# Decay rows by transpose, neighbouring X/U moves interleaved, GpSimd convolutions and holds placed anew in an eight-core attention and experts kernel

## What was changed

The decay rows were the product of an identity with the gate columns, made on GpSimd and spread by a 128x512 matmul with ones; now four transposes of a broadcast gate column write the rows. U64 of one pair and X64 of the next, and the same of 128, can be issued as one piece that alternates between the two (XU64.0, XU128.0, XU64.2, XU128.2). GpSimd gets a piece (hold) that waits until an inversion has ended; the last tap of its convolutions moves from ScalarE to it. Slab 1 is loaded ahead of the table, and TensorE waits for the table only at the first decay rows. The norm step has three operations in place of four, and the eight small powers of key sizes become two. VectorE can take put, W, vt, ms and y pieces that ScalarE had. All five lists are written anew (ScalarE's is left out here); z5, z6 and z7 now stand ahead of X32.0 in TensorE's.

```diff
-FIRST_SLABS = 6
+BEFORE_TABLE, LATE_AFTER = 2, 12
...
 PE_ORDER = words(
-    "kq0@0 kq1@1 bc0@2 kq2@3 bc1@7 kq3@5 bc2@6 kq4@4 bc3@0 ss0@2 gq0@1 kq5@5 ss1@3 kq6@7 ss2@6 kq7@2 z0@4 gq1@3 "
-    "bc4@1 gq2@6 ss3@7 v0@0 gq3@4 ss4@5 bc5@1 z1@3 ss5@7 gq4@2 ss6@5 bc6@6 v1@0 z2@1 gq5@3 ss7@4 z3@7 gq6@2 z4@6 "
-    "v2@5 bc7@1 v3@7 vt0@0 X32.0@6 gq7@1 U32.0@3 v4@6 X32.1@2 X64.0@4 v5@3 U64.0@2 U32.1@4 v6@5 X64.1@0 v7@1 "
-    "U64.1@2 T64.0@4 z5@0 X128.0@7 T64.1@2 vt1@4 U128.0@0 X128.1@7 vt2@2 W0@4 U128.1@0 W1@7 vt3@2 O0@4 W2@0 O1@7 "
-    "X32.2@6 W3@2 O2@4 U32.2@0 X32.3@7 O3@6 y0@2 vt4@3 U32.3@0 X64.2@4 o0@7 U64.2@6 vt5@2 X64.3@0 z6@4 T64.2@5 "
-    "U64.3@0 z7@6 X128.2@1 y1@0 vt6@5 U128.2@3 T64.3@1 y2@0 vt7@4 W4@3 X128.3@2 O4@1 W5@3 o1 U128.3@0 o2 W6@5 O5@1 "
-    "W7@2 y3@4 O6@3 y4@0 O7@6 o3 y5@5 o4 y6@1 o5 y7@2 o6 o7")
+    "kq0@0 kq1@1 kq2@2 bc0@3 bc1@4 kq3@5 kq4@7 ss0@6 v0@2 gq0@0 bc2@3 z0@1 kq5@6 bc3@4 kq6@3 ss1@2 ss2@5 kq7@0 "
+    "gq1@7 z1@2 bc4@5 z2@0 ss3@6 gq2@7 ss4@1 ss5@4 v1@6 gq3@7 gq4@1 v2@2 bc5@3 ss6@4 gq5@5 z3@7 z4@3 z5@1 bc6@0 "
+    "z6@4 bc7@7 z7@5 ss7@3 vt0@1 gq6@6 v3@4 X32.0@1 X32.1@5 U32.0@0 gq7@1 U32.1@3 X64.0@2 v4@7 XU64.0@5 v5@0 vt1@3 "
+    "U64.1@2 T64.0@6 v6@5 T64.1@4 X128.0@1 v7@2 XU128.0@6 vt2@3 vt3@1 W0@7 U128.1@4 W1@6 O0@3 W2@7 W3@4 O1@1 O2@6 "
+    "O3@3 X32.2@7 X32.3@4 U32.2@1 U32.3@7 y0@4 X64.2@6 vt4@1 y1@3 XU64.2@4 o0@7 T64.2@6 U64.3@4 o1 X128.2@0 T64.3@3 "
+    "y2@6 vt5@4 XU128.2@0 o2 W4@3 U128.3@6 vt6@5 O4@1 W5@0 vt7@4 W6@2 O5@3 y3@6 W7@5 O6@1 y4@0 O7@4 o3 y5@2 o4 y6@3 "
+    "o5 y7@5 o6 o7")
...
 DVE_ORDER = words(
-    "mset0 beta0 ck0 scan0 ck1 ck2 scan1 scan2 norm0 ck4 norm1 bp0 norm2 scan3 ck5 scan4 bp1 norm3 ck7 norm4 bp2 "
-    "scan5 bp3 norm5 bp4 scan6 norm6 inv0.0 inv1.0 inv2.0 inv3.0 inv4.0 inv5.0 inv6.0 inv7.0 inv8.0 inv9.0 scan7 "
-    "bp5 bp6 norm7 U32.0 cv2 bp7 U32.1 cv3 inv0.1 inv1.1 inv2.1 inv3.1 inv4.1 inv5.1 inv6.1 inv7.1 inv8.1 inv9.1 "
-    "cv4 O0 O1 cv5 U32.2 O2 O3 U32.3 cv6 cv7 O4 O5 sx4 O6 O7 sx5 sx6 sx7")
+    "mset0 ck0 scan0 ck1 beta0 norm0 scan1 scan2 ck3 bp0 ck4 norm1 norm2 ck5 bp1 scan3 norm3 bp2 norm4 ck6 norm5 "
+    "scan4 bp3 scan5 bp4 norm6 bp5 inv0.0 inv1.0 inv2.0 inv3.0 inv4.0 inv5.0 inv6.0 inv7.0 inv8.0 inv9.0 scan6 "
+    "norm7 scan7 U32.0 U32.1 bp6 cv3 bp7 put1 cv4 inv0.1 inv1.1 inv2.1 inv3.1 inv4.1 inv5.1 inv6.1 inv7.1 inv8.1 O0 "
+    "inv9.1 O1 ms1 O2 U32.2 O3 U32.3 cv5 ms2 put3 cv6 vt4 cv7 W4 vt6 O4 ms4 W6 O5 ms5 O6 ms6 O7 sx6 y5 y6")
 POOL_ORDER = words(
-    "rhs0 rhs1 rhs2 rhs3 ck3 diag0 rhs4 rhs5 kn0 diag1 ck6 diag2 rhs6 diag3 kn1 diag4 rhs7 ext0 ext1 kn2 cv0 diag5 "
-    "diag6 kn3 cv1 diag7 ext2 ext3 sc0 sx0 kn4 sc1 sx1 kn5 kn6 kn7 sc2 sx2 sc3 sc4 sx3 sc5 sc6 sc7")
+    "ck2 diag0 cv0 diag1 diag2 ck7 diag3 kn0 diag4 ext0 diag5 ext1 cv1 diag6 hold0 ext2 diag7 cv2 ext3 qs0 sc0 sx0 "
+    "sc1 sx1 sc2 sx2 kn1 sc3 sx3 hold1 sc4 sx4 sc5 sx5 sc6 sc7 sx7")
...
+for (_kind, _n), _b in list(BANK_OF.items()):
+    if _kind in FUSED:
+        BANK_OF["U" + _kind[2:], _n] = BANK_OF["X" + _kind[2:], _n + 1] = _b
...
-NORM = 4
+NORM = 3
...
-        ring.load(sp, 0)
+        for n in range(BEFORE_TABLE):
+            ring.load(sp, n)
         sp.dma_start(const[:], t["table"]).then_inc(table_loaded, 16)
-        for n in range(1, FIRST_SLABS):
+        for n in range(BEFORE_TABLE, LATE_AFTER):
             ring.load(sp, n)
         mix.load(sp, t)
         sp.dma_start(acc[:], t["x"]).then_inc(acc_loaded, 16)
-        for n in range(FIRST_SLABS, ATT_SLABS + RING):
+        for n in range(LATE_AFTER, ATT_SLABS + RING):
             ring.load(sp, n)
...
+        def blocks(n, width):
+
+            for g in range(n * CG, n * CG + CG):
+                for p in range(PG):
+                    at = ((g % CG) * PG + p) * width
+                    yield g, g % BG, p, slice(at, at + width)
+
+        def x64(out, g, s, p, cols, r):
+            return mm(out[r + 32:r + 64, cols], Bm[r:r + 32, g, p, r + 32:r + 64], Td[r:r + 32, s, p, :], start=True, stop=True)
+
+        def u64(out, g, s, p, cols, r):
+            return mm(out[r:r + 32, cols], X[r + 32:r + 64, s, p, 0:32], Ud[r + 32:r + 64, s, p, :], start=True, stop=True)
+
+        def x128(out, g, s, p, cols):
+            return mm(out[64:P, cols], Bm[0:64, g, p, 64:P], T64[:, s, p, :], start=True, stop=True)
+
+        def u128(out, g, s, p, cols):
+            return mm(out[0:64, cols], X[64:P, s, p, 0:64], U[64:P, s, p, 64:P], start=True, stop=True)
+
...
+        def solve_two(step, n):
+
+            width = int(step[2:]) // 2
+            solve_ready("U" + step[2:], n)
+            solve_ready("X" + step[2:], n + 1)
+            out = free_bank(step, n)
+            for a, b in zip(blocks(n, width), blocks(n + 1, width)):
+                if step == "XU64":
+                    for r in (0, 64):
+                        last_u = u64(out, *a, r)
+                        last_x = x64(out, *b, r)
+                else:
+                    last_u = u128(out, *a)
+                    last_x = x128(out, *b)
+            last_u.then_inc(step_mm["U" + step[2:]], 1)
+            last_x.then_inc(step_mm["X" + step[2:]], 1)
+
...
         def spread(g):
 
-            pe.wait_ge(rows_done, g + 1)
+            if g == 0:
+                pe.wait_ge(table_loaded, 16)
+            pe.wait_ge(gate_step, GATE_STEPS + 1)
             out = free_bank("bc", g)
-            mm(out[:], ones[:], rows(g), start=True, stop=True).then_inc(spread_done, 1)
+            for p in range(PG):
+                j = g * PG + p
+                last = tr(out[:, p * S:p * S + S], gate[1][:, j:j + 1].to_broadcast([P, P]), ident)
+            last.then_inc(spread_done, 1)
...
-        pe.wait_ge(table_loaded, 16)
-        pe.wait_ge(consts_set, 4)
...
-                f(raw[:, at % NRAW].rearrange("p a n -> p (a n)"), out[:], ACT.Copy)
-            for a in range(TILES):
-                last = f(convolved(x, g)[:, a, :], out[:, a * S:a * S + S], ACT.Copy,
-                         scale=convw[:, x, g, a, TAPS - 1:TAPS])
+                last = f(raw[:, at % NRAW].rearrange("p a n -> p (a n)"), out[:], ACT.Copy)
+            else:
+                for a in range(TILES):
+                    last = f(convolved(x, g)[:, a, :], out[:, a * S:a * S + S], ACT.Copy,
+                             scale=convw[:, x, g, a, TAPS - 1:TAPS])
...
         def norm(g):
 
             dve.wait_ge(ss_done, g + 1)
-            heads = slice(g * HG, g * HG + HG)
             out = ps("ss", g)
-            v.tensor_scalar(kk[:, heads], out[:, 0:HG], L2_EPS, None, ALU.add).then_inc(norm_step, 1)
-            v.tensor_scalar(qq[:, heads], out[:, HG:2 * HG], L2_EPS, P * RMS_EPS, ALU.add, ALU.mult).then_inc(norm_step, 1)
+            if g == 0:
+                dve.wait_ge(beta_done, 1)
+            mine = slice(g * PG, (g + 1) * PG)
+            pairs = lambda x: x[:, mine].rearrange("p (b h) -> p b h", b=HG)
+            v.scalar_tensor_tensor(pairs(ic), out[:, 0:HG].unsqueeze(2).to_broadcast([P, HG, RF]), L2_EPS, pairs(beta),
+                                   ALU.add, ALU.mult).then_inc(norm_step, 1)
+            v.tensor_scalar(sizes[:, g], out[:, 0:2 * HG], L2_EPS, None, ALU.add).then_inc(norm_step, 1)
             dve.wait_ge(norm_step, g * NORM + 1)
-            v.reciprocal(ik[:, heads], kk[:, heads]).then_inc(norm_step, 1)
-            dve.wait_ge(norm_step, g * NORM + 3)
-            if g == 0:
-                dve.wait_ge(beta_done, 2)
-            pairs = lambda x: x[:, g * PG:(g + 1) * PG].rearrange("p (b h) -> p b h", b=HG)
-            v.tensor_tensor(pairs(c), pairs(beta), ik[:, heads].unsqueeze(2).to_broadcast([P, HG, RF]),
-                            ALU.mult).then_inc(norm_step, 1)
+            v.reciprocal(c[:, mine], ic[:, mine]).then_inc(norm_step, 1)
...
+        def put(n):
+
+            dve.wait_ge(step_ev["U32"], n + 1)
+            dve.wait_ge(u_zero, 1)
+            if n * CG >= BG:
+                dve.wait_ge(step_mm["W"], (n + 1) * CG - BG)
+            for r in range(0, P, QUAD):
+                last = v.tensor_copy(U[r:r + QUAD, slots(n), :, r:r + QUAD], Ud[r:r + QUAD, slots(n)])
+            last.then_inc(put_done["vector"], 1)
+
+        def updates(g):
+            dve.wait_ge(step_mm["W"], g + 1)
+            v.tensor_copy(X[:, g % BG].rearrange("p a n -> p (a n)"), ps("W", g)[:]).then_inc(w_ev["vector"], 1)
+
+        def vt(g):
+            dve.wait_ge(vt_done, g + 1)
+            dve.wait_ge(knorm_done, g // BG + 1)
+            two = lambda x: x.rearrange("p (b n) -> p b n", b=HG)
+            v.tensor_tensor(two(V[:, g].rearrange("p a n -> p (a n)")), two(ps("vt", g)[:]),
+                            knorm[:, g * HG:(g + 1) * HG].unsqueeze(2).to_broadcast([P, HG, RF * P]),
+                            ALU.mult).then_inc(vt_ev["vector"], 1)
+
+        def mean_squares(g):
+            dve.wait_ge(step_ev["O"], g + 1)
+            before = [i for i in range(g) if done_by("ms", i) == "vector"]
+            if before:
```

(146 more changed lines are left out.)

52 lines of the change are left out of this document (31 added, 21 removed), and 11 rows, old and new, of the table ACT_ORDER.

## What the kernel has to compute

```python
qkvz = hidden_states @ w_qkvz                # 128 tokens x 256, 16 key heads, 32 value heads of 128
ba = hidden_states @ w_ba
...
x = lax.conv_general_dilated(x, conv_w, ...)  # 4 taps, one channel at a time
x = jax.nn.silu(x).transpose(0, 2, 1)
...
beta = jax.nn.sigmoid(b)
g = -jnp.exp(A_log) * jax.nn.softplus(a + dt_bias)
q = l2norm(q) * DK ** (-0.5)
k = l2norm(k)
def step(state, inp):
    q_t, k_t, v_t, g_t, b_t = inp
    state = state * jnp.exp(g_t)[..., None, None]
    kv_mem = jnp.einsum('bhkv,bhk->bhv', state, k_t)
    delta = (v_t - kv_mem) * b_t[..., None]
    state = state + jnp.einsum('bhk,bhv->bhkv', k_t, delta)
    o = jnp.einsum('bhkv,bhk->bhv', state, q_t)
    return (state, o)
...
xg = out * jax.nn.silu(z)
y = xg * lax.rsqrt(jnp.mean(xg * xg, axis=-1, keepdims=True) + RMS_EPS) * norm_w
return y.reshape(B, S, VDIM) @ w_out
```

## The kernel as it stood

| | |
|---|---|
| median of 3 runs (us) | 212.76 (212.75 to 214.25) |
| profiled execution, its own time | 214.24 |
| its span, slowest core (cores: 208.7 to 212.5) | 212.5 |
| last matmul of the attention, us into the span | 143.7 |
| TensorE busy in the span | 195.1 (92%) |
| TensorE waits for the first inversion | 6.4 |
| VectorE busy in 32 to 52 | 19.76 of 20 |
| TensorE granted clock, 62 to 72 | 0.57 |
| TensorE granted clock, 72 to 82 | 0.92 |
| GpSimd busy in 52 to 62 | 9.68 of 10 |
| ScalarE busy in 82 to 102 | 19.17 of 20 |
| the z projection of one group, 4 matmul instructions | 1.91 |
| X64 or U64 of one pair of groups | 0.62 |
| X128 or U128 of one pair of groups | 1.07 |

### One profiled run, no edit

One profiled execution on the slowest core, in us unless ns is written; L12 is line 12 of the kernel. 1 busy time (PEld: TensorE's weight loads), 2 busy tenths in 40 slices (PEclk: granted clock), 3 DMA queues, 4 the chain that ended last, 5 costly groups with the idle time before them and its releaser, 6 DMA issues.

```text
span 212.5 us, 5102 instructions; the slowest of 8 cores (208.7 to 212.5 us)
## 1 busy us (share of the span) xinstructions
PE 195.1 (92%) x1924; PEld 166.4 (78%) x1924; DVE 146.5 (69%) x396; ACT 127.6 (60%) x323; POOL 83.1 (39%) x98
## 2 busy tenths in 40 slices
PE   2899999999942999999999999999999999999991
PEld 2698897786642899799866989987888999988880
DVE  0759999999999959998691013416968977884222
ACT  3158563963250559989887894767329666863220
POOL 4142999979999402002904033802680000000001
PEclk9999999999995599999999999999999999999997
DMA  5999975335670045500034013246999999910000
GB/s 121 280 298 331 341 251 204 108 99 178 190 214 14 5 147 168 188 0 5 3 102 154 21 46 105 74 155 194 264 305 327 340 353 328 344 69 0 0 0 25
DMA packets 10535, 33.73 MB, mean 159 GB/s; under 512 B 1168, under 2 KB 1808, under 8 KB 10512
## 3 DMA queue, kind: packets, MB, share of 16 engines
q1 hardware_dynamic: 10512, 33.42, 49.4%
HBM read 33.28 MB, written 0.13 MB: 157 GB/s over the span
## 4 chain that ended last, share of the span: by engine, by line
PE 37%; issue 29%; DVE 25%; POOL 4%; DMA 3%; ACT 1%; SPq 0%; POOLq 0%
DVE kq L732 9%; PE bank L516 7%; PE bank L405 6%; DVE decay L756 4%; PE bank L497 4%; PE bank L489 4%; DMA const<-in_table 3%; POOL wr L1104 3%; PE bank L414 3%; DVE prod L800 2%; PE bank L480 2%; PE bank L478 2%; PE bank L504 2%; PE bank L439 2%; PE bank L465 1%
## 5 line engine op out<-in xcount | busy, mean ns | idle before, releaser
L405 PEld LDWEIGHTS bank<-head,slabs 128*128 128x128 f32 x256 | 33.1, 207 | 4.6 <-issue 2.9
L405 PE MATMUL bank<-head,slabs 128*128 128x128 f32 x256 | 34.6, 293 | 0.7 <-DMA const<-in_table 0.7
L1166 PE MATMUL bank<-wr,xr 128*128 128x384 f32 (+1 forms) x144 | 31.4, 367 | 0.0
L1166 PEld LDWEIGHTS bank<-wr,xr 128*128 128x128 f32 x144 | 25.9, 188 | 2.1
L1001 POOL TENSOR_TENSOR rstd<-rstd,powers 128x1 f32<-128x1 f32 x3 | 2.3, 770 | 53.3 <-DVE rstd L992 53.3
L732 DVE SCALAR_TENSOR_TENSOR kq<-bank,const,kq 128x127 f32<-128x127 f32 (+2 forms) x72 | 18.8, 333 | 2.6 <-ACT kq L567 2.6
L839 DVE TENSOR_TENSOR xg<-bank,sz 128x512 f32<-128x512 f32 x8 | 5.5, 685 | 19.8 <-PE bank L497 19.7
L732 DVE SCALAR_TENSOR_TENSOR vv<-bank,const,vv 128x127 f32<-128x127 f32 (+2 forms) x72 | 18.8, 337 | 0.0
L1320 DVE SCALAR_TENSOR_TENSOR h<-bank,cw,sg 128x96 f32<-128x96 f32 (+1 forms) x48 | 12.5, 321 | 8.8 <-ACT sg L1221 7.5
L917 POOL TENSOR_TENSOR ms<-ss,qq 128x4 f32<-128x4 f32 x8 | 2.2, 273 | 37.7 <-ACT squares L646 37.7
L414 PE MATMUL bank<-slabs,head 128*128 128x512 f32 x32 | 15.4, 605 | 0.0
(11 more groups left out here) (180 smaller groups left out, 448.8 us busy)
## 6 DMA issues: line engine op xcount, KB each, us to landing
slabs<-in_weights SPq DMA_DIRECT2D x36, 512.0 KB, 5.3
slabs<-in_weights SPq DMA_DIRECT2D x12, 384.0 KB, 4.8
more_slabs<-in_weights SPq DMA_DIRECT2D x12, 384.0 KB, 10.6
more_slabs<-in_weights SPq DMA_DIRECT2D x8, 512.0 KB, 11.7
const<-in_table SPq DMA_DIRECT2D x1, 227.5 KB, 6.6
head<-in_head SPq DMA_DIRECT2D x1, 224.0 KB, 3.0
late<-in_late SPq DMA_DIRECT2D x1, 176.0 KB, 11.6
acc<-in_x SPq DMA_DIRECT2D x1, 128.0 KB, 11.9
```

The source lines that it names most:

```text
L405: last = mm(out[:, a * S:a * S + S], w[:, k, a * P:a * P + P], xT[:, k, :], start=(k == 0), stop=(k == KT - 1))
L1166: last = mm(bank[c % 2][:, 0:n], xr[x][:, k, :], w[y][:, k, :], start=(k == 0 and x == y), stop=(k == KT - 1 and x == 1))
```

## Timing with the edit

Faster: a run takes 2.8% less time than it did.

The changed kernel takes 207.25 us (median of 4 runs, 206.49 to 207.92) against 212.96 before; the ratio is 0.972 with a 95% interval of 0.967 to 0.977. The profiled execution took 206.49 us, with a span of 204.3 us on its slowest core; the slowest core before had 212.5. Executions in which one die ran at a lower clock are left out of all times here, and where a kernel has no interval too few were left for one.

What follows compares the result with a forecast made beforehand. VectorE was taken to bound the attention until the first inversion, then TensorE without a gap for about 75 us; 6 us before X32.0 and 10 behind it gave 212.8 - 16 + 4.5 = 201.3 us, range 197 to 207.

Steps and rivals of the forecast that it cites:

- The inversion beside GpSimd: First inversion on VectorE: with one GpSimd convolution left after ext1, it loses 4.5 of the 6.5 us.
- the inversion would start 1 us earlier: Ahead of the first inversion: slab 1 before the table, shorter norms and a lighter GpSimd start it about 1 us earlier.
- The overlap, 3.3 us: TensorE behind X32.0: four alternated pieces each save one of two moves if neighbours overlap, 2 x 0.6 + 2 x 1.07 us.
- the projections, 5.7 us: TensorE: z5 to z7 leave the stretch behind X32.0, 5.7 us, and fit into the idle 6.4 us ahead of it.
- 1 us from a higher clock: TensorE behind X32.0: a shorter gap before it returns some of the low clock, about 1 us.
- 4.5 us of new stalls: TensorE behind X32.0: with less filler it meets busy ScalarE and the latency of solve chain and tail, costing 4.5 us.
- a way to a slower time: Behind X32.0: ScalarE and second inversion hold TensorE, its clock falls, all 16 us return; 214 us; slower by over 1%: 0.02.

## Looking back

### Why the prediction was right in its direction and main cause, and too low by 6 us

**The direction and the main cause were right.** The time fell by 5.7 us (212.96 to 207.25), where a fall from 212.8 to 201.3 was forecast; that is half of it. 207.25 lies just above the end of the forecast's range, 207; 0.972 of its starting value of 212.8 is 206.8, just inside. The main cause of the gain is that three z projections, each 1.9 us of TensorE's work that nothing waits for early, now fill time in which TensorE had waited for the first inversion, VectorE's inversion of the small diagonal blocks: the wait went from 6.3 to 0.8 us in the mean of the cores. With only the projections put back behind the inversion, the kernel took 1.6% more (0.988 of the time before, in place of 0.972), and its mean span was 5.1 us longer, where the whole change made it 7.0 shorter. Two lesser parts: with each of the four pieces that alternate two moves taken apart into its two, the span was 2.4 us longer (time 2.2 us), and with GpSimd kept busy in the inversion 1.5 us. The three come to more than 7.0, so they are not to be added up. The decay rows, 3.7 us less of TensorE's work (8.3 to 4.6), were not put back alone, and what the shorter norms, the earlier slab and the work moved from ScalarE to VectorE bring was not measured.

**The inversion beside GpSimd was right.** Beside a busy GpSimd VectorE's first inversion had taken 16.7 us, and it was forecast to lose 4.5 us with GpSimd kept out of a part of it; it lost 4.7 (16.6 to 11.9 in the mean). GpSimd is idle for the first 4.0 to 4.3 us of it, because its next convolution waits for ScalarE; with that wait at 2.9 to 3.0 us the inversion took 13.0. The same copy of two elements takes 0.17 us with GpSimd idle and 0.89 us when GpSimd multiplies are put beside it. The Trainium skill, "SBUF — State Buffer", section "Who interferes with whom", says that a VectorE operation with two SBUF inputs, or a copy in a mode that uses both ports, and a GpSimd operation that reads SBUF block each other for whole instructions. The trace agrees: beside the multiplies a product of two inputs with 98 elements took 1.08 us in place of 0.26, and the reduction of the same 98 elements, with one input, took 0.26 us in both kernels.

**Step that failed: the inversion would start 1 us earlier.** The earlier slab, the shorter norms and a lighter GpSimd were to bring that; it starts 1.6 us later (49.0 to 50.6), which is 2.6 us of the miss. VectorE, full up to there before, now idles. The changed kernel's timelines of VectorE and GpSimd show the order of the waits:

```profile
45.02 0.68 DVE L824 TENSOR_TENSOR Pm<-bank,Lc 128x512 f32<-128x512 f32 x1
47.49 1.22 DVE L814 TENSOR_TENSOR_SCAN decay<-bank,idents 128x512 f32<-128x512 f32 x1 [1.80 <-PE bank L581]
...
48.85 1.04 POOL L993 TENSOR_TENSOR Lc<-decay,c 128x512 f32<-128x512 f32 x1 [1.32 <-issue]
49.85 0.73 POOL L1016 TENSOR_TENSOR Bc<-Bd,const 128x256 f32<-128x256 f32 x1
50.54 0.73 POOL L1019 TENSOR_TENSOR Bo<-Bd,const 128x256 f32<-128x256 f32 x1
...
51.30 0.71 DVE L851 STREAM_TRANSPOSE Nt<-Bc 128x512 f32<-128x512 f32 x1
```

VectorE's scan of group 5 waits 1.8 us for TensorE's decay rows. In GpSimd's list the product of that scan (48.85) stands ahead of the last extraction of blocks (49.85 to 51.27), and the inversion can start only behind that. TensorE, busy for all of 40 to 50 us, had become the slower one, with value and z projections ahead of those decay rows; on three cores (2, 3 and 4) it also had a granted clock of 0.83 to 0.84 in 40 to 50 us. Whether another order on GpSimd or TensorE would start the inversion earlier wasn't tried.

**The overlap, 3.3 us, and the projections, 5.7 us, had the right size and were worth less.** Two moves that alternate run nearly in the time of one: two 64-wide ones in 1.08 us in place of twice 1.07, two 32-wide ones in 0.69 to 0.86 in place of twice 0.62, on the four cores where TensorE does not stop within them. What TensorE so saves it partly loses in stops, which the forecast had as a sum of their own: they are 4.1 us with the moves taken apart and 5.0 with them alternated, so that 2.4 us of span are left of the 3.3. With the projections put back they are 3.4, and the span is 5.1 us longer.

**A term that brought nothing: 1 us from a higher clock.** The low clock of TensorE behind its wait for the inversion is gone (0.57 before, 1.00 in the changed kernel, in 62 to 72 us on the slowest core of each), but it is low at new places. In the mean of the cores and the whole span the granted clock is 0.979 before and 0.980 after.

**Step that failed: 4.5 us of new stalls would come from ScalarE and the latency of the solve chain.** The size was near, by luck; the cause was another. ScalarE was not it: it is busy 12.1 of 20 us in 82 to 102, where it was 19.2. TensorE stops for 5.1 us in the mean in the middle of the small joins, the 32x32 matmuls that put inverted blocks together, where no semaphore is waited for. The long stops stand at the same matmul on all eight cores (with 40 matmuls left of the fourth join, and 17 and 18 left of two later ones). The stops had been 0.3 us before, when wider work stood between the joins. The instructions come too slowly: on the slowest core each long stop ends 2.2 us after one packet of the instruction queue (2.2 to 2.9 on all cores), such packets come no closer there than 3.4 to 4.3 us apart, and one holds the instructions of 128 matmuls with their weight loads, which TensorE runs in about 1.35 us when they are 32x32. With 3.8 us of wide matmuls put between the joins, the stops fell to 2.4 us and the kernel was no slower (0.964 against 0.972). With the first join delayed by 3.7 us, they fell to 2.7 us and the end came only 1.5 us later. So a microsecond won ahead of the joins is partly lost in them again. One of the three stops, the one at 94 us, grew with the wide matmuls behind it (0.4 to 0.8 us before, 1.5 to 2.2 on six cores), and why is open. The Trainium skill, "Runtime: NRT & Kernel Launch", section "Instruction fetch mechanics", says that instructions come in blocks of 16 KiB or 256 instructions, which this trace bears out, and that the cost at a block's edge is mostly hidden, which it is not here: the measurement decides.

After the second row of stops the clock is low as well. TensorE's busy time and granted clock on the slowest core:

```profile
92.00:102.00 10.00, 6.86 (x303) 6.04 (x302) 6.43 (x26) 3.81 (x11) 4.14 (x5) 0.80 0.01 3
102.00:112.00 10.00, 10.00 (x156) 8.10 (x155) 8.08 (x36) 6.47 (x17) 3.84 (x4) 0.85 0.26 78
```

0.80 and 0.85 are a mixture of 2.4 and 1.2 GHz. Four transposes of 128x128 at 98.57 us take 1.04 us, and four of the same kind 0.44 at 121.92.

**The sum.** In the mean of the cores, the first join (X32.0) came 3.2 us earlier where 6 were forecast. The start, 1.6 us later and not 1 earlier, accounts for nearly all of the difference, and the forecast's own terms, 4.5 and 1, made only 5.5. The stretch behind it became 3.9 us shorter where 5.5 were forecast (10 less 4.5 of stalls); 1 us of the difference is the clock's. The forecast's starting value for that stretch, about 75 us, was 76.4 by the start and end that it quotes. That is 7.1 in place of 11.5. The time fell by 5.7 and not by 7.1: it follows the slowest core, and holds more than its span (206.49 for 204.3 in the profiled execution, 214.24 for 212.5 before), and another execution of the changed kernel had a slowest core of 205.4 us and took 207.92. The forecast had also named a way to a slower time: ScalarE and the second inversion hold TensorE in two gaps of 8 us behind the first join, and its clock falls. Two groups of gaps with a low clock behind the second are what the trace shows, at a third of that size (5.1 of 16 us) and with another cause.

### What to carry to other kernels

Look for the place where the engine that sets the end waits, and move independent work of that engine ahead of it; that alone was most of this gain. Then look at what the gain runs into. Pauses that no semaphore explains, in the middle of long runs of tiny instructions, are not cured by earlier data: here they grew from 2.7 to 5.0 us when the data came 3.7 us earlier. Wider work between the runs shortened them to 2.4 us; fewer instructions might too, which was not tried. And keep GpSimd idle while VectorE runs a chain of small dependent operations with two inputs, but ask whether the time so won is on the path: here 3.7 us were worth 1.5.

### What the runs showed that had not been expected

- TensorE can run out of instructions. Runs of 32x32 matmuls (128, with their weight loads, in about 1.35 us) outpace instruction packets that come 3.4 to 4.3 us apart; a stop lasts 0.2 to 2.8 us.
- About 3.8 us of added TensorE work cost no time that can be seen (mean span 202.4 against 203.2 and 203.5), since it stood where instructions were short.
- Two 64x64 moves in different quarters of the array run in the time of one (1.08 us for both), when they are alternated instruction by instruction, and two 32x32 ones nearly so (0.69 to 0.86 us, against 0.62 for one).
- ScalarE's delay helped VectorE: GpSimd waited for it at the start of the inversion, and with that wait 1.0 to 1.4 us shorter the inversion took 1.1 us longer.
